# First-layer causal mask: zeroing the future keys on GpSimd instead of adding a mask in front of the scores

### What is the reference?

```python
attn = jnp.einsum('bqhd,bkhd->bhqk', q, k) * scale
causal = jnp.tril(jnp.ones((T, T), dtype=bool))
attn = jnp.where(causal, attn, -jnp.inf)
attn = jax.nn.softmax(attn, axis=-1)
out = jnp.einsum('bhqk,bkhd->bqhd', attn, v).reshape(B, T, C)
```

### What was edited?

With `SELECT_FROM = (0, SLOTS)` all slots of the first layer, and none of the second, mask on GpSimd: TensorE's mask matmul in `scores` is left out, and after ScalarE's exp GpSimd writes zero over the entries of future keys, in place, in the 128 x (2 x 128) diagonal block of each group. `weigh` waits for that instead of for the exp. The mask matmuls of `max_group` stay. Some GpSimd work (`rest`, the rows of the routing, the last part, the scatter) takes another place in the slots, between the two masks of a slot, and a semaphore of the V buffer's setup is merged with another.

```diff
+SELECT_FROM = (0, SLOTS)
+
+def selected(layer, now, slot, i):
+    first = SELECT_FROM[layer]
+    earlier = 0 if layer == 0 else 2 * B * (SLOTS - SELECT_FROM[0])
+    return earlier + 2 * (SLOTS - first) * (now - layer * B) + 2 * (slot - first) + i + 1
...
-                mm(bank[:, 0:P], W.causal[:, :], W.ident16[:, :], start=True, stop=False,
-                   skip_group_check=True)
+                on_gpsimd = slot >= SELECT_FROM[layer]
+                if not on_gpsimd:
+                    mm(bank[:, 0:P], W.causal[:, :], W.ident16[:, :], start=True, stop=False,
+                       skip_group_check=True)
                 last = mm(bank[:, 0:T - kt * P],
                           A.k_stack[:, cur, half, pair, kt * P:(kt + 1) * P],
-                          A.q_stack[:, cur, pair, kt * P:T], start=False, stop=True, skip_group_check=True)
+                          A.q_stack[:, cur, pair, kt * P:T], start=on_gpsimd, stop=True, skip_group_check=True)
...
-                pe.wait_ge(A.probs_ready, GROUPS * at + g + 1)
+                if slot >= SELECT_FROM[layer]:
+                    pe.wait_ge(A.probs_masked, selected(layer, at, slot, i))
+                else:
+                    pe.wait_ge(A.probs_ready, GROUPS * at + g + 1)
...
+        def mask_future(slot, i):
+
+            g = 2 * slot + i
+            pool.wait_ge(A.probs_ready, GROUPS * now + g + 1)
+            pool.sem_inc(W.passed, 1)
+            diagonal = A.probs[:, g % 4, :, 0:P]
+            g_.affine_select(diagonal, diagonal, [[0, 2], [1, P]], ALU.is_ge, never, 0, -1).then_inc(A.probs_masked, 1)
+
         for slot in range(SLOTS):
+            if has(n) and slot >= SELECT_FROM[layer]:
+                mask_future(slot, 0)
+            if slot == 9 and has(n + 2):
+                last_part(1)
+            if slot == 11 and has(n - 2) and layer == 0:
+                route_gpsimd_rows(pool, nc, R, W, n - 2, nxt)
+            if slot == 6 and has(n + 2):
+                rest(0)
+            if slot == 8 and has(n + 2):
+                rest(1)
+            if slot >= 8 and has(n - 3):
+                scatter(pool, nc, R, W, n - 3, cur, slot - 8)
+            if has(n) and slot >= SELECT_FROM[layer]:
+                mask_future(slot, 1)
...
             if slot == 10 and has(n - 2) and layer == 0:
                 route_gpsimd_rstd(pool, nc, R, W, n - 2, 1)
-                route_gpsimd_rows(pool, nc, R, W, n - 2, nxt)
             if slot == 5 and has(n + 2):
                 first_part(0, A.q_ready)
-                rest(0)
             if slot == 7 and has(n + 2):
                 last_part(0)
                 first_part(1, A.k_ready)
-                rest(1)
-            if slot == 9 and has(n + 2):
-                last_part(1)
...
-            if slot >= 8 and has(n - 3):
-                scatter(pool, nc, R, W, n - 3, cur, slot - 8)
```

More of the change, by code:

```diff
@@ L92, in __init__ @@
         self.square_sum = sb("square_sum", [P, 2, TT])
-        self.mean_kept = sem("mean_kept")
+        self.mean_kept, self.probs_masked = sem("mean_kept"), sem("probs_masked")
         (self.xn_stats, self.xn_var, self.xn_rstd, self.xn_ready, self.xnt_full, self.xnt_ready) = (sem(name) for name in
@@ L111, in __init__ @@
             "y_full y_ready y_stats y_var y_rstd y_normed".split())
-        (self.x_ready, self.xn_eps, self.y_eps, self.v_zeroed, self.v_set, self.rows_set, self.rows_written) = (sem(name) for name in
-            "x_ready xn_eps y_eps v_zeroed v_set rows_set rows_written".split())
+        (self.x_ready, self.xn_eps, self.y_eps, self.v_set, self.rows_set, self.rows_written) = (sem(name) for name in
+            "x_ready xn_eps y_eps v_set rows_set rows_written".split())
 def max_schedule():
@@ L350, in body @@
             if slot == 11 and isinstance(n, int) and n == -2:
-                pe.wait_ge(A.v_set, layer + 1)
+                pe.wait_ge(A.v_set, 2 * layer + 2)
             if slot == 11 and has(n + 2):
@@ L620, in attention_gpsimd @@
     g_ = nc.gpsimd
+    never = g_.to_reg(0.0)
     layer = R.layer
@@ L665, in body @@
             if slot == 1 and isinstance(n, int) and n == -2:
-                g_.memset(A.v_aug[:, :, :, :, :], 0.0).then_inc(A.v_zeroed, 1)
-                pool.wait_ge(A.v_zeroed, layer + 1)
+                g_.memset(A.v_aug[:, :, :, :, :], 0.0).then_inc(A.v_set, 1)
+                pool.wait_ge(A.v_set, 2 * layer + 1)
                 g_.memset(A.v_aug[:, :, :, :, D:D + 1], 1.0).then_inc(A.v_set, 1)
```

### What does the profiler show before the change?

One profiled execution on the slowest core, in us unless ns is written; L12 is line 12 of the kernel. 1 busy time (PEld: TensorE's weight loads), 2 busy tenths in 40 slices (PEclk: granted clock), 3 DMA queues, 4 the chain that ended last, 5 costly groups with the idle time before them and its releaser, 6 DMA issues.

```text
span 2680.4 us, 62859 instructions
## 1 busy us (share of the span) xinstructions
PE 2097.1 (78%) x17788; PEld 1343.9 (50%) x17788; DVE 1772.1 (66%) x5291; ACT 1419.2 (53%) x3258; POOL 1059.0 (40%) x1213
## 2 busy tenths in 40 slices
PE   2899999898999947999548998888888896289800
PEld 1355455454555536999514554444544453277700
DVE  3777777677777623555368778778777873255567
ACT  0366666566666633777305665655556565166600
POOL 1112434334443355777421223333333333566611
PEclk9799999999999966999769999999999998599955
DMA  6232233322234031222334334333433223133243
GB/s 149 64 98 71 69 83 97 97 72 70 81 91 104 16 105 50 69 67 68 79 91 113 84 101 107 94 86 96 116 97 94 73 78 97 45 91 89 85 135 118
DMA packets 212520, 233.88 MB, mean 87 GB/s; under 512 B 30572, under 2 KB 191916, under 8 KB 204012
## 3 DMA queue, kind: packets, MB, share of 16 engines
q1 hardware_dynamic: 192236, 193.55, 27.7%
q0 software_dynamic: 17792, 36.76, 4.3%
q10 hardware_dynamic: 2240, 0.44, 0.1%
HBM read 127.98 MB, written 103.72 MB: 86 GB/s over the span
## 4 chain that ended last, share of the span: by engine, by line
PE 45%; DVE 21%; issue 12%; DMA 6%; ACT 5%; SPq 5%; POOL 4%; DVEq 1%; POOLq 0%; ACTq 0%
PE o_ps L196 7%; DVE neg_max L493 6%; PE m_ps L218 6%; PE s_ps L1357 5%; PE s_ps L180 5%; PE m_ps L1367 5%; PE m_ps L213 4%; DMA k_stack<-stack_dram 3%; PE s_ps L178 3%; PE misc L238 2%; SPq L1471 2%; ACT probs L377 2%; SPq L1479 1%; PE misc L297 1%; DVE xn L537 1%
## 5 line engine op out<-in xcount | busy, mean ns | idle before, releaser
L493 DVE TENSOR_REDUCE neg_max<-m_ps 128x1 f32<-128x384 f32 (+3 forms) x1408 | 861.9, 638 | 334.1 <-PE m_ps L218 320.5
L377 ACT ACTIVATE probs<-s_ps 128x1024 f32<-128x1024 f32 (+3 forms) x1024 | 693.4, 702 | 431.2 <-PE s_ps L180 422.9
L218 PE MATMUL m_ps<-k_stack,q_stack 128*128 128x128 bf16 (+3 forms) x2048 | 519.0, 308 | 0.0
L180 PE MATMUL s_ps<-q_stack,k_stack 128*128 128x512 bf16 (+3 forms) x2048 | 506.1, 302 | 0.0
L213 PE MATMUL m_ps<-causal_sb,ident_sb 128*128 128x128 bf16 (+2 forms) x1408 | 355.3, 252 | 160.0 <-DVE neg_max L493 102.5
L178 PE MATMUL s_ps<-ident_sb,causal_sb 128*128 128x128 bf16 x2048 | 410.6, 221 | 30.2 <-ACT probs L377 19.5
L196 PE MATMUL o_ps<-probs,v_aug 128*32 128x512 f32 (+3 forms) x4096 | 382.3, 445 | 0.0
L1456 POOL DMA_INDIRECT token_out<-x_out,x_ids x278 | 296.8, 1068 | 158.4 <-issue 86.1
L1196 POOL DMA_INDIRECT sorted_in<-route_rows,route_row x256 | 255.9, 1000 | 195.5 <-DVE route_row L1041 112.7
L1390 ACT ACTIVATE x_hidden<-s_ps,x_tile 128x128 f32<-128x128 f32 x828 | 243.6, 366 | 125.3 <-PE s_ps L1357 87.8
L213 PEld LDWEIGHTS m_ps<-causal_sb,ident_sb 128*128 128x128 bf16 x1408 | 138.2, 98 | 309.4 <-DVE neg_max L493 239.1
(11 more groups left out here) (207 smaller groups left out, 2810.6 us busy)
## 6 DMA issues: line engine op xcount, KB each, us to landing
q_stack<-stack_dram SPq DMA_DIRECT2D x64, 512.0 KB
k_stack<-stack_dram SPq DMA_DIRECT2D x64, 512.0 KB
stack_dram<-part SPq DMA_DIRECT2D x64, 384.0 KB
x_rows<-sorted_in SPq DMA_DIRECT2D x278, 65.0 KB
stack_dram<-part SPq DMA_DIRECT2D x64, 256.0 KB
stack_dram<-part SPq DMA_DIRECT2D x64, 128.0 KB
route_shared<-token_out SPq DMA_DIRECT2D x16, 512.0 KB, 4.0
last_got_sb<-token_out SPq DMA_DIRECT2D x16, 512.0 KB, 4.2
```

The lines of the kernel that those rows point to most:

```text
L180: last = mm(bank[:, 0:T - kt * P], A.k_stack[:, cur, half, pair, kt * P:(kt + 1) * P], A.q_stack[:, cur, pair, kt * P:T], start=False, sto ...
L218: last = mm(bank[:, h - h0, :], A.q_stack[:, nxt, pair, qt * P:(qt + 1) * P], A.k_stack[:, nxt, half, pair, 0:keys], start=False, stop=(h ...
L377: do(A.probs[:, g % 4, :, 0:T - kt * P], W.s_ps[:, 2 * (g % 2):2 * (g % 2) + 2, 0:T - kt * P], ACT.Exp, scale=SCALE).then_inc(A.probs_read ...
L493: v.tensor_reduce(A.neg_max[:, ph, qt, h0:h0 + heads], W.m_ps[:, g % 2, 0:heads * (qt + 1) * P].rearrange("p (h k) -> p h k", h=heads), AX ...
```

### How fast was the old version?

| | before |
|---|---|
| median of 3 runs | 2682.44 us (2680.9 to 2683.83) |
| the profiled execution's own time | 2682.18 us |
| its span in the trace | 2680.4 us |
| busy, share of the span: PE, PEld, DVE, ACT, POOL | 78%, 50%, 66%, 53%, 40% |
| mean granted TensorE clock | 0.916 |

### What happened to the run time?

Run time went up by 2.2%.

| | before | after |
|---|---|---|
| median (4 runs each, same chip) | 2683.14 us | 2742.24 us (2737.77 to 2743.93) |
| ratio, 95% interval | | 1.0218 (1.0200 to 1.0235) |
| span of the profiled execution | 2680.4 us | 2736.0 us |
| busy over the span: PE, DVE, ACT, POOL | 2097.1, 1772.1, 1419.2, 1059.0 us | 2069.3, 1798.9, 1417.6, 1263.2 us |

The account below looks back on a forecast made before the run. TensorE was taken to set the first attention's pace. Of about 57 us of removed mask matmuls 42 come back, less 13 for waits on selects: net 29 us, giving 2653 us, between 2626 and 2690, with 0.74 for faster.

Parts of the forecast that it names:

- What bounds the first attention: First attention: TensorE sets the pace, busy 226 of each 250 us, with VectorE at 184 (74%) getting closer.
- The gain: TensorE, first attention: 1024 mask matmuls at about 0.06 us, about 57 us removed; 15 us don't come back, 42 do.
- The cost of a select: GpSimd, first attention: 512 selects at an estimated 0.4 us, 13 us a batch, bringing GpSimd to about 65% busy.
- The charge for it: Weighing: some selects wait behind a 1.15 us subtraction or GpSimd's own waits; 0.8 us a batch, 13 us in all.
- The strongest way to the other side: Weighing: GpSimd's fixed order makes TensorE stand 5 us a batch, 80 lost against 42 gained, 2720 us; chance of slower 0.19.
- The second layer: Second layer: it keeps its mask, and no difference was expected there.

### Why was the prediction wrong?

The forecast was 2653 us, between 2626 and 2690, and the kernel took 2742.

**What bounds the first attention: right only as far as it went.** TensorE, busy 226 of 250 us, was read as the engine that sets the pace, with VectorE at 74% getting closer. But VectorE was already what TensorE waited for most there: 12.3 us for the row maxima and 8.6 us for the ranks of the routing in 500 us. A share of 74% over a stretch says nothing about the places where VectorE is the last to end.

**The gain: a term sized too large.** 57 us of mask matmuls were to go and 42 us to come back. With the masks left out and nothing put in their place the kernel took 2666.9 us against 2683.2 us with GpSimd's work in the same order and the masks kept: 16 us. TensorE's waits for the maxima rose from 12.3 to 20.6 us and those for the ranks from 8.6 to 12.1 us, in 500 us each.

**The cost of a select: right in itself, wrong in what it does.** 0.4 us was estimated and 0.411 us measured, 13 us a batch on GpSimd against (1263.2 - 1059.0) / 16 = 12.8 measured. The charge for it, 0.8 us a batch or 13 us in all, is the step that failed: it counted only TensorE's wait for a select, and put what the selects do to VectorE and to GpSimd's other work at nothing. Its measured price, from the kernel without masks and selects to the changed one, is 75 us (2666.9 to 2742.2). Of the forecast's error of 89 us, 26 lie in the gain and 62 here. The 75 us have two parts:

- About 50 us come from the selects' being on GpSimd at all. With all 512 made on a buffer that nobody reads, and TensorE waiting for none, the kernel took 2716.5 us. This part is the main cause of the loss. Its path, as the traces show it, leads through VectorE and, for a smaller part, through GpSimd's own late work. With those selects ten batches took 24.1 us longer (529.1 to 553.2), and VectorE was busy 21.3 us longer in them with the same 1116 instructions, while a new wait of TensorE for GpSimd's late routed rows came to 4.8 us in 500. In the changed kernel the split of the maxima into bf16 parts, four VectorE operations that take 0.18 to 0.19 us undisturbed, took 0.64, 0.53, 0.43 and 1.10 us in the batch looked at, each ending within 0.05 us of a GpSimd operation; VectorE's busy time over the span grew by 26.8 us (1772.1 to 1798.9) with the same 5291 instructions. Its 64 products of the heads' outputs, which read PSUM, stayed at 291 ns, and the reductions of the maxima, from PSUM too, at 639 and 638 ns.
- About 25 us come when TensorE waits for the selects and not for the exp. With the routed rows and a scatter of slot 11 moved behind that slot's second select, a 2.0 us stall of TensorE a batch vanished and 17 of these came back (2725.1 us; 14 by the ratios). The other 8 to 11 us were not traced to a wait.

The page "SBUF — State Buffer" of the Trainium skill, section "Who interferes with whom", bears on the first part: VectorE's copies and casts in a mode that uses two ports, and its operations with two SBUF inputs against a GpSimd operation that reads SBUF, share a pair of ports with GpSimd; whoever issues first holds it for the whole instruction, and the other blocks; on this chip a `tensor_reduce` never contends. The trace agrees: casts and two-input subtractions end with GpSimd's operations (a subtraction at 411.31 us beside one of GpSimd at 411.26), and the reductions from PSUM don't lengthen (639 and 638 ns). The prediction had GpSimd's added time and took it as harmless outside the weighing.

**TensorE's own busy time.** The prediction had no term for it. Over ten batches the changed kernel took 47.5 us longer than the one without masks and selects (529.1 to 576.6), and 22.1 of these are TensorE being busy longer (459.4 to 481.4 us) with the same matmuls, at a mean granted clock of 0.96 against 0.99. So nearly half of the price is no wait in the trace. With the selects on the unread buffer it was 7.1 of 24.1 us, at 0.98. How much of it the clock alone makes was not isolated. An estimate from these rows: 3% of 576.6 us, about 17 us in ten batches at most.

**What halving the select's time showed.** With selects of 128 x 2 elements (0.20 us instead of 0.41) on the unread buffer the kernel took 2694.8 us, so that of the 1.9% that those selects cost 1.0% goes with their size. How the other half splits between their fixed 0.2 us and the waits for exp that now stand in GpSimd's queue was not measured. Nor was the share of the lengthened VectorE operations parted from that of GpSimd's late work: with the short selects VectorE's busy time falls by 16.3 us and the time by 22 (27 by the ratios).

**Where VectorE's delay surfaces doesn't matter.** With the ranks taken ahead of the split in the changed kernel, TensorE's wait for them (20.2 us in 500) vanished, and its wait for the maxima rose from 19.6 to 36.2 us; the kernel took 2743.2 us, the same as the changed kernel. VectorE's work in that slot as a whole is late.

**The strongest way to the other side came near the time by another path.** It gave 2720 us, with 80 us lost to TensorE standing for selects in GpSimd's fixed order, against 42 gained. 75 us were lost against 16 gained, and at most a third of that loss was TensorE standing for selects. That 75 lies near 80 is luck: the greater part arose with nobody waiting for a select. The new places of GpSimd's other work cost nothing by themselves: ratio 1.0006 (0.9997 to 1.0016) with the masks kept on TensorE.

**The second layer** was to stay as it is. It does: in the profiled executions the changed kernel is 58.8 us behind at the last batch's mix matmul of the first layer (1049.3 against 990.5 us), and 55.6 us at the end (2736.0 against 2680.4).

### What carries over to other kernels?

Before work is moved off the busiest engine, look at what that engine waits for in the slots concerned: time that it gives up where another engine ends last doesn't come back, and one run with the work left out and nothing put in its place gives the ceiling of the gain, here 16 us of 57. Work given to GpSimd isn't free because GpSimd has idle time: beside a VectorE for which the busiest engine already waits, look for short VectorE operations that end just when a GpSimd operation ends, and expect more of them. Where an in-order engine takes on a step of the critical loop, the work that stands in its queue between two such steps is the latency to count (here 1.04 and 1.07 us), not the mean load.

### What did the runs show of the hardware?

- VectorE's casts and subtractions on 128 x 32 elements, 0.18 to 0.19 us undisturbed, took up to 1.11 us beside a GpSimd operation and ended with it, in the kernel before too (396.08 to 397.19 us, with GpSimd's subtraction ending at 397.16).
- An affine select on GpSimd took 411 ns for 128 x 256 f32 elements and 199 ns for 128 x 2, so that about half of it was fixed.
- A TensorE stall can cost twice. After one 2.5 us wait for the ranks the granted clock was 0.50, the 1.2 GHz level, while TensorE was busy all the time, as the changed kernel's window shows (us, busy PE, PEld, DVE, ACT, POOL, granted clock, DMA share, GB/s):

```profile
411.50:414.00 2.50, 2.50 (x10) 2.07 (x11) 2.00 (x10) 0.00 (x0) 0.60 (x1) 0.50 0.37 130
```

It isn't so each time: behind the 2.5 us wait that ended at 532.4 us the granted clock from 532.4 to 535.5 was 1.00. Of the eleven such waits from 296 to 890 us a fall followed six, and of the nine waits for a select from 300 to 800 us it followed two (0.64 from 549.9 to 554.4 us). In the kernel before, the mix matmuls follow a 1.0 us wait, and from 398 to 402 us the granted clock was 1.00:

```profile
398.00:402.00 4.00, 3.81 (x35) 2.85 (x36) 3.69 (x14) 1.53 (x2) 1.10 (x1) 1.00 0.23 79
```

What this adds to the time was not isolated.
